# Two feed-forwards that normalise their own input, with the row moments taken one stage earlier and the output stored by tile

**Profile.** One profiled execution on the slowest core, in us unless ns is written; L12 is line 12 of the kernel. 1 busy time (PEld: TensorE's weight loads), 2 busy tenths in 40 slices (PEclk: granted clock), 3 DMA queues, 4 the chain that ended last, 5 costly groups with the idle time before them and its releaser, 6 DMA issues. The chain is left out here.

```text
span 3107.7 us, 52027 instructions
## 1 busy us (share of the span) xinstructions
PE 2933.2 (94%) x16052; PEld 2356.7 (76%) x16052; DVE 1948.6 (63%) x3124; ACT 1610.8 (52%) x3107; POOL 1260.9 (41%) x975
## 2 busy tenths in 40 slices
PE   5999999999979869999999999999999999999698
PEld 5888888888768747777777777777777777777586
DVE  5666556665644237678667676766776676776441
ACT  3565556555622155565565565566556555655220
POOL 3334334432211234445445444444544454454211
PEclk9999999999989989999999999999999999999899
DMA  1000000000011011221121131122122111211111
GB/s 68 35 34 20 13 34 34 20 13 34 1 48 39 23 56 55 60 68 44 42 83 39 32 90 53 28 74 62 32 59 62 57 49 49 83 39 32 41 46 50
DMA packets 73147, 139.89 MB, mean 45 GB/s; under 512 B 13328, under 2 KB 14608, under 8 KB 71888
## 3 DMA queue, kind: packets, MB, share of 16 engines
q1 hardware_dynamic: 72912, 137.08, 14.5%
HBM read 134.16 MB, written 2.10 MB: 44 GB/s over the span
## 5 line engine op out<-in xcount | busy, mean ns | idle before, releaser
L1041 POOL TENSOR_TENSOR mx_w_lo<-mx_raw,mx_w_hi 128x512 fp32r<-128x512 f32 x291 | 378.9, 1305 | 467.0 <-ACT mx_w_hi L1129 467.0
L366 POOL TENSOR_TENSOR at_by_cos<-at_by_cos,at_by_sin 128x512 f32<-128x512 f32 x80 | 103.3, 1291 | 351.3 <-DVE at_by_sin L509 351.3
L91 PE MATMUL mx_O<-mx_o_hi,mx_u_lo 128*128 128x512 f32 x520 | 218.6, 420 | 12.7 <-POOL mx_u_lo L1031 12.7
L1031 POOL TENSOR_TENSOR mx_u_lo<-mx_u,mx_u_hi 128x512 fp32r<-128x512 f32 x130 | 170.7, 1320 | 97.4 <-ACT mx_u_hi L1121 97.2
L598 ACT ACTIVATE at_prob<-at_score,rope_rows 128x512 f32<-128x512 f32 (+3 forms) x256 | 131.4, 526 | 149.8 <-DVE rope_rows L528 149.8
L93 PE MATMUL mx_O<-mx_o_hi,mx_u_hi 128*128 128x512 f32 x520 | 204.3, 393 | 0.0
L92 PE MATMUL mx_O<-mx_o_lo,mx_u_hi 128*128 128x512 f32 x520 | 204.1, 393 | 0.0
L1595 DVE TENSOR_TENSOR mx_pairs<-mx_A,mx_cb 128x512 f32<-128x512 f32 x256 | 164.3, 683 | 59.4 <-ACT mx_A L1206 39.8
L1129 ACT ACTIVATE mx_w_hi<-mx_raw 128x512 fp32r<-128x512 f32 x291 | 178.1, 624 | 40.5 <-PE mx_A L93 21.9
L1560 DVE SCALAR_TENSOR_TENSOR mx_acc<-mx_A,mx_conv_s,mx_acc 128x511 f32<-128x511 f32 (+2 forms) x192 | 143.3, 747 | 84.4 <-ACT mx_acc L1160 79.9
L1068 POOL TENSOR_TENSOR mx_grown<-mx_grown,mx_skipT 128x512 f32<-128x512 f32 x96 | 120.4, 1275 | 156.1 <-DVE mx_grown L1603 156.1
(11 more groups left out here) (236 smaller groups left out, 8776.2 us busy)
## 6 DMA issues: line engine op xcount, KB each, us to landing
mx_raw<-in_w_mix SPq DMA_DIRECT2D x355, 256.0 KB, 2.6
rope_stage<-in_w_qkv SPq DMA_DIRECT2D x8, 1536.0 KB, 6.7
f_raw<-in_L_gu SPq DMA_DIRECT2D x20, 512.0 KB, 3.4
rope_stage<-in_w_o SPq DMA_DIRECT2D x8, 1024.0 KB, 5.3
f_d_raw<-in_L_d SPq DMA_DIRECT2D x20, 256.0 KB, 3.3
tables_signs<-mx_parts SPq DMA_DIRECT2D x192, 4.0 KB, 1.8
keep_resid<-in_x SPq DMA_DIRECT2D x1, 2048.0 KB, 8.3
out<-keep_resid SPq DMA_DIRECT2D x1, 2048.0 KB, 7.1
```

Of the source, the lines that this page charges most:

```text
L91: pe.matmul(out, w_lo, x_hi, start=first, stop=False, **kw)
L1031: pool.tensor_tensor(u_lo[:, m], u[:, m], u_hi[:, m].bitcast(F32), ALU.subtract)\
L1041: pool.tensor_tensor(w_lo[:, n % WS], raw[:, at], w_hi[:, n % WS].bitcast(F32), ALU.subtract)\
```

**Old kernel.**

| | before |
|---|---|
| median of 3 runs | 3112.92 us (3111.08 to 3114.32) |
| the profiled execution | 3109.45 us, span 3107.7 us, mean granted clock 0.98 |
| PE busy | 2933.2 us (94%) |
| DVE busy | 1948.6 us (63%) |
| ACT busy | 1610.8 us (52%) |
| POOL busy | 1260.9 us (41%) |
| transfers | 139.89 MB, mean 45 GB/s |

**Reference program.**

```python
def _layernorm(x, axis=-1, eps=1e-05):
    m = jnp.mean(x, axis=axis, keepdims=True)
    v = jnp.var(x, axis=axis, keepdims=True)
    return (x - m) / jnp.sqrt(v + eps)

def _L0_ffn_ref(x, W_gate, W_up, W_down):      # D_MODEL 512, D_FF 1376; _L1_ffn_ref is the same
    up = jnp.einsum('td,fd->tf', xf, W_up)
    gate = jax.nn.silu(jnp.einsum('td,fd->tf', xf, W_gate))
    h = gate * up
    y = jnp.einsum('tf,df->td', h, W_down)
...
    x = x + _L0_attn_ref(_layernorm(x, axis=-1), ...)   # 32 heads, causal, rotary
    x = x + _L0_ffn_ref(_layernorm(x, axis=-1), ...)
    x = x + _L1_attn_ref(_layernorm(x, axis=-1), ...)   # a state-space mixer, 128 heads
    x = x + _L1_ffn_ref(_layernorm(x, axis=-1), ...)
```

**Modification.** A class `Norm` holds the steps of a norm. Each feed-forward runs its own norm inside its scope: its first two weight tiles are loaded from the scope's start, the first one in two parts (gate and up columns), and the first gate product starts when four of the eight token tiles are turned; the other four are turned behind it. Row moments of the last three norms are taken by the stage in front (attention's last round, the first feed-forward, the mixer's last stage), each tile right behind its residual add; the first norm takes them itself, tile by tile, and now with one root for all eight tiles instead of two for four each. In the mixer's last stage the two small matmuls for the sum of squares move from behind the output product into its middle. The down product keeps its order for weight tiles 0 to 6; the last four run token tile by token tile, behind one wait for all 11 splits. The output is stored by tile behind each add, and the store's scope is gone. The loops over weight tiles are written out.

```diff
--- before.py
+++ after.py
...
+def row_moments(dve, keep, stats, t, done):
+    dve.bn_stats(stats, keep["resid"][:, t, :]).then_inc(done, 1)
+    dve.wait_ge(done, t + 1)
+    return dve.bn_aggr(keep["meanvar"][:, t, :], stats)
+class Norm:
...
+        self.keep, self.normed, self.banks = keep, normed, banks
+        self.eps_done, self.rstd_done = s.sem("eps"), s.sem("rstd")
+        self.normed_done, self.turned_done = s.sem("normed"), s.sem("turned")
+        self.hi_done, self.lo_done = s.sem("n_hi"), s.sem("n_lo")
...
+    def add_eps(self, dve):
+        var = self.keep["meanvar"][:, :, 1]
+        dve.tensor_scalar(var, var, LN_EPS, None, ALU.add).then_inc(self.eps_done, 1)
+    def root(self, pool):
+        pool.wait_ge(self.eps_done, 1)
+        pool.tensor_tensor(self.keep["rstd"][:], self.keep["meanvar"][:, :, 1], self.keep["half"][:],
+                           ALU.pow).then_inc(self.rstd_done, 1)
+    def normalise(self, dve, t):
+        if t == 0:
+            dve.wait_ge(self.rstd_done, 1)
+        dve.tensor_scalar(self.normed(t), self.keep["resid"][:, t, :], self.keep["meanvar"][:, t, 0:1],
+                          self.keep["rstd"][:, t:t + 1], ALU.subtract, ALU.mult).then_inc(self.normed_done, 1)
+    def turn(self, pe, t):
+        pe.wait_ge(self.normed_done, t + 1)
+        if t >= 4:
+            pe.wait_ge(self.lo_done, t - 3)
+        for j in range(KT):
+            last = pe.transpose(self.banks[t % 4][:, j * P:(j + 1) * P], self.normed(t)[:, j * P:(j + 1) * P],
+                                self.keep["ident"][:])
+        last.then_inc(self.turned_done, 1)
+    def high(self, act, t):
+        act.wait_ge(self.turned_done, t + 1)
+        act.activation(self.tile("xT_hi", t), self.quad(t), ACT.Copy).then_inc(self.hi_done, 1)
+    def low(self, dve, t):
+        dve.wait_ge(self.hi_done, t + 1)
+        dve.tensor_tensor(self.tile("xT_lo", t), self.quad(t), self.tile("xT_hi", t).bitcast(F32),
+                          ALU.subtract).then_inc(self.lo_done, 1)
+def layernorm(nc, keep, tag, fresh):
...
+        normed, stats = s.sb("normed", [P, TT, HID]), s.sb("stats", [P, TT, 6])
+        stats_done, moments_done = s.sem("stats"), s.sem("moments")
...
+        norm = Norm(s, keep, lambda t: normed[:, t, :], turned)
...
+            if fresh:
+                for t in range(TT):
+                    row_moments(dve, keep, stats[:, t, :], t, stats_done).then_inc(moments_done, 1)
+                dve.wait_ge(moments_done, TT)
+            norm.add_eps(dve)
+            for t in range(TT):
+                norm.normalise(dve, t)
+            for t in range(TT):
+                norm.low(dve, t)
...
+            norm.root(pool)
...
+                norm.turn(pe, t)
...
+                norm.high(act, t)
...
                     elif kind == "W":
                         t = ST * b + idx
                         dve.tensor_tensor(resid[:, t, :], bank[:], resid[:, t, :], ALU.add).then_inc(ring_free, 1)
+                        if last:
+                            dve.wait_ge(ring_free, RING + x.use + 1)
+                            row_moments(dve, keep, stage[:, 0, 6 * t:6 * t + 6], t, stats_done)
...
             def last_stage(w):
-                out(w, 0, 0, MT)
+                out(w, 0, 0, MT // 2)
                 pe.wait_ge(q["sq_sum"], 2 * NC * (BATCH * GROUPS + 1) + 2)
                 pe.matmul(T[:, 2 * P:2 * P + 1], square_sum[:, 0], ones[:, 0:1], start=True, stop=False)
                 pe.matmul(T[:, 2 * P:2 * P + 1], square_sum[:, 1], ones[:, 0:1], start=False, stop=True)\
                   .then_inc(q["ss"], 1)
+                out(w, 0, MT // 2, MT)
...
             def last_stage(w):
                 sum_squares(w, 0, 0)
                 sum_squares(w, 0, 1)
+                w.gone("out_done")
+                w.gone("x_late")
+                w.gone("new_full")
+                for t in range(ST):
+                    row_moments(dve, keep, x_late[:, 6 * t:6 * t + 6], t, stats_done)
                 mean(w, 0)
+                for t in range(ST, TT - 1):
+                    row_moments(dve, keep, x_late[:, 6 * t:6 * t + 6], t, stats_done)
                 add_out(w, 0)
+                w.need("out_done", 1)
+                row_moments(dve, keep, x_late[:, 6 * TT - 6:6 * TT], TT - 1, stats_done)
...
-def feed_forward(nc, keep, tag, w_gu, w_gu_tail, w_d, w_d_tail):
+def feed_forward(nc, keep, tag, w_gu, w_gu_tail, w_d, w_d_tail, out=None):
...
+        stats, stats_done = s.sb("stats", [P, TT, 6]), s.sem("stats")
...
+        def normed(t):
+            return d_raw[:, t - ST, :] if t >= ST else (gate, h)[t // 2][:, t % 2, :]
+        norm = Norm(s, keep, normed, bank[4:8])
...
+        def cols(f):
+            return P if f < FT - 1 else F_TAIL
+        def parts(f):
+            w = 2 * cols(f)
+            return [slice(0, P), slice(P, w)] if f == 0 else [slice(0, w)]
+        def split_count(f, part=0):
+            return part + 1 if f == 0 else f + 2
...
+            for f in range(FT):
+                m, slot = cols(f), f % 2
+                if f >= 2:
+                    sp.wait_ge(lo_done, split_count(f - 2, 1))
+                for n, w in enumerate(parts(f)):
+                    src = w_gu[f * P:(f + 1) * P, :, w] if m == P else w_gu_tail[:, :, w]
+                    sp.dma_start(raw[:, slot, :, w], src).then_inc(up_loaded if n else loaded[slot], 16)
+            sp.wait_ge(norm.turned_done, TT)
...
+            if out is not None:
+                for t in range(TT):
+                    sp.wait_ge(added, t + 1)
+                    sp.dma_start(out[t * P:(t + 1) * P, :], resid[:, t, :]).then_inc(stored, 16)
+                sp.wait_ge(stored, 16 * TT)
...
+            norm.root(pool)
+            for f in range(FT):
+                for n, w in enumerate(parts(f)):
+                    pool.wait_ge(hi_done, split_count(f, n))
+                    pool.tensor_tensor(w_lo[:, f % 2, :, w], raw[:, f % 2, :, w], w_hi[:, f % 2, :, w].bitcast(F32),
+                                       ALU.subtract).then_inc(lo_done, 1)
...
+            def split(f, n=0):
+                w = parts(f)[n]
+                act.wait_ge(up_loaded if n else loaded[f % 2], 16 * (f // 2 + 1))
+                if f >= 2:
+                    act.wait_ge(up_full, BATCH * (f - 1))
+                act.activation(w_hi[:, f % 2, :, w], raw[:, f % 2, :, w], ACT.Copy).then_inc(hi_done, 1)
...
+            norm.high(act, 0)
+            norm.high(act, 1)
+            split(0, 0)
+            norm.high(act, 2)
+            norm.high(act, 3)
+            split(0, 1)
+            for t in range(ST, TT):
+                norm.high(act, t)
+            for f in range(FT):
+                if f + 1 < FT:
+                    split(f + 1)
+                silu(f)
...
+            def gate_or_up(f, b, g):
+                m, slot = cols(f), f % 2
+                if b == 0:
+                    pe.wait_ge(lo_done, split_count(f, g))
+                if f and g == 0:
+                    pe.wait_ge(bank_free, BATCH * (f - 1) + b + 1)
...
+                mm.then_inc(up_full if g else gate_full, 1)
...
+            for t in range(ST):
+                norm.turn(pe, t)
+            pe.wait_ge(norm.lo_done, ST)
+            gate_or_up(0, 0, 0)
+            for t in range(ST, TT):
+                norm.turn(pe, t)
+            gate_or_up(0, 0, 1)
+            pe.wait_ge(norm.lo_done, TT)
+            gate_or_up(0, 1, 0)
+            gate_or_up(0, 1, 1)
+            for f in range(1, FT):
                 for b in range(BATCH):
-                    toks = slice(b * SEQ, (b + 1) * SEQ)
-                    pe.wait_ge(bank_free, BATCH + BATCH * f + b - 1)
-                    for g, full in ((0, gate_full), (1, up_full)):
-                        for k in range(KT):
-                            mm = product(pe, bank[2 * b + g][0:m, :], w_hi[:, slot, k, g * m:(g + 1) * m],
-                                         w_lo[:, slot, k, g * m:(g + 1) * m], xT_hi[:, k, toks], xT_lo[:, k, toks],
-                                         k == 0, k == KT - 1)
...
-            for k in range(FT):
-                n = down_rows(k)
+                    gate_or_up(f, b, 0)
+                    gate_or_up(f, b, 1)
+            for k in range(FT - DR):
                 pe.wait_ge(d_lo_done, k + 1)
                 if k == 0:
-                    pe.wait_ge(bank_free, BATCH + BATCH * FT)
-                pe.wait_ge(h_lo_done, BATCH + BATCH * (k + 1))
+                    pe.wait_ge(bank_free, BATCH * FT)
+                pe.wait_ge(h_lo_done, BATCH * (k + 1))
                 for t in range(TT):
-                    tok = slice(t * P, (t + 1) * P)
-                    mm = product(pe, bank[t][:], hT_hi[0:n, k, tok], hT_lo[0:n, k, tok],
-                                 d_hi[0:n, k % DR, :], d_lo[0:n, k % DR, :], k == 0, k == FT - 1)
-                    if k == FT - 1:
-                        mm.then_inc(out_full, 1)
```

(121 more changed lines are left out.)

22 lines of the change are left out of this document (4 added, 18 removed).

**Estimate beforehand.** PE was busy 94% of the span, so its waits around norms and at the end counted. Terms 22.6 + 1.0 + 3.0 - 2.8 - 4.6 + 4.7 = 23.9 us saved gave 3089 us, between 3081 and 3098.

**After the run.** Change in run time: -0.75%.

| | before | changed |
|---|---|---|
| median | 3112.73 us (3111.08 to 3114.32, 4 runs) | 3087.62 us (3087.03 to 3091.84, 4 runs) |
| span of the profiled execution | 3107.7 us | 3085.3 us |
| PE busy | 2933.2 us (94%) | 2937.7 us (95%) |
| granted clock, mean | 0.98 | 0.984 |

The ratio is 0.9925, 95% interval 0.9912 to 0.9939: 25.1 us faster by the medians, 22.4 us by the spans. PE's busy time is 4.5 us higher, so all of the gain is time in which PE had waited.

What follows compares the result with a forecast made beforehand.

Steps and rivals of the forecast that it cites:

- The norms of the feed-forwards: Both feed-forwards' norms, up to PE's first product: 22.7 us shrinks by 11.3 us each, twice, 22.6 us saved.
- The path from adding epsilon to the first product: Feed-forward norm: epsilon and root 1.6 us, normalising 0.6, four turned tiles 3.7, last halves about 1.7; 7.6 us.
- The turning of the other four tiles: Feed-forward norm: turning four more tiles now stands in PE's stream, costing about 2.7 us.
- The moments in front: Moments are taken before the norm's barrier, at the price of about 1.1 us for the last tile.
- The third norm: First turned tile came after 6.3 us; now needs 2.2 and 1.1 in front, so 3.0 us saved.
- The first norm: It waits for all moments and then the root: 2.8 us lost.
- The mixer's end: The mixer's earlier sum of squares gives about 1 us more saved.
- The down product: PE waits for all splits before weight tile 7: 2.3 us lost in each feed-forward, twice 4.6 us.
- the way to a slower kernel: Down product's stall drops PE's clock; 96 matmuls take 19 us more in both feed-forwards, about 3127 us; slower, chance 0.03.
- The end: After the last add, 8.6 us for one 2 MB transfer becomes 3.9 with the last tile alone: 4.7 us saved.

**Why the sum came out near, and where its terms were off.**

The main cause of the 25 us is that the two feed-forwards begin their first product 14 us sooner after the residual add in front: 24.7 us became 10.5 in the first, 24.4 became 10.4 in the second. Two parts make it, and both were shown by undoing them. With the weights waiting for the norm and the product for all eight tiles the kernel took 3105.4 us, 17.8 more than the 3087.6 of the changed kernel; with the row moments of three norms back on the path it took 3106.0, 18.4 more. The second figure includes 5.1 us in the norm in front of the mixer. The two don't have to add up to 25: both kernels keep what the change loses elsewhere, 9.7 us in the down products and 3.0 us in the first norm. They also differ from the kernel before in the norm itself, which there had its root split in two and hid one half behind moments.

The forecast was 3089 us, and 3087.6 was measured. It was near partly by luck, because misses cancelled: the down products lost 5.1 us more than forecast, and the norms of the feed-forwards gained 4.2 and the end 0.9 more. The steps below are read from one execution of each kernel, whose spans lie 22.4 us apart, where the medians lie 25.1 apart. Step by step, by the traces:

- **The norms of the feed-forwards, 22.6 us forecast: 26.8 measured (12.1 and 14.7).** The path from adding epsilon to the first product was forecast at 7.6 us, and the changed kernel took 7.6 (871.96 to 879.58), though two of its parts were off and cancelled: epsilon and the root for all eight tiles took 1.9 us instead of 1.6, the last high and low half 1.4 instead of 1.7. The turning of the other four tiles was priced at 2.7 us, about what it took in the kernel before (2.76 us from 877.17, more than half of it at a granted clock of 0.50); between products at the full clock it took 1.67 (884.04 to 885.71). And the second feed-forward starts at the full granted clock. Busy time in the second feed-forward by window, the first 12 products before and after the change (window, its length, busy us and counts of PE, weight load, DVE, ACT and POOL, granted clock, DMA share, GB/s):

```profile
2914.60:2919.90 5.30, 5.27 (x12) 4.13 (x13) 0.00 (x0) 1.33 (x2) 2.38 (x1) 0.50 0.55 185
```

```profile
2894.40:2897.30 2.90, 2.85 (x12) 2.32 (x13) 2.80 (x4) 0.00 (x0) 1.15 (x1) 1.00 0.23 47
```

The granted clock is 0.50 in the first (1.2 GHz) and 1.00 in the second (2.4 GHz), 2.4 us for the same 12 matmuls. PE had idled 9.9 us ahead of the first window and 1.4 ahead of the second. In the first feed-forward the idle time was 1.4 us as well and the product still began at the low clock, so this part of the gain is not one to count on. The Trainium skill, "TensorE: Matmul & The Clock Gate", section "What's actually happening", says that a gate in front of the array passes half or all of the pulses of a 2.4 GHz clock, by how busy PE has been; the two levels are in the rows above.

- **The overlap's two halves.** With the weights early but all eight tiles turned first the kernel took 3096.6 us: the start on four tiles is worth 9.0 us by the medians, 10.7 by the stretches of the trace from the add in front to the end of the gate and up products. The early weights are worth the rest, 8.8 us by the medians and 9.0 by the stretches. The forecast had taken them together.

- **The moments in front, 1.1 us for the last tile forecast: 0.95 measured.** The last tile's moments end 1.64 us after its add began where the add alone took 0.69. Behind attention's earlier adds they cost nothing: from the first add of the last round to the last one it took 43.7 us before and 43.8 after, since DVE idles 2.03 us between those adds in the kernel before.

- **The third norm, 3.0 us forecast: 2.4.** The first tile was turned 2.8 us sooner and not 3.0, as the root for all eight tiles took 1.64 us where the second half's took 1.32. The other 0.4 us went behind that, where turning the last four tiles took 3.0 us instead of 2.4.

- **The first norm, 2.8 us forecast to be lost: 3.0 lost** up to attention's first product. A further 1.0 us in attention is within what that stretch varies by between executions, so it isn't laid to the change.

- **The mixer's end, 1 us forecast: 1.4** over the whole stretch of tables and mixer. That stretch starts with 14 matmuls at the low clock instead of 9, about 1 us lost, and it took between 1795.2 and 1796.3 us in the kernels that keep this part of the change, so the size is known to about half a us only. No run took this part back alone.

- **The down product, 4.6 us forecast to be lost: 9.7 lost. This step of the sum failed.** The stall was foreseen and its size was right, 4.8 us for the 4.6 forecast: with weight tile 7 back in the old order, so that the last split runs under its products, the down products took 2.4 us less in the second feed-forward and 3.9 in the first. Two things were left out of the sum. First, the granted clock fell behind the stall, which the forecast had named as the way to a slower kernel but put at nothing in its sum. It fell in one of the two feed-forwards, and 8 matmuls ran up to 0.43 us apart instead of 0.23, 1.5 us. The stall and the first of them (duration in the second column, 0.39 us at the full clock):

```profile
1045.58 0.50 PE L91 MATMUL f_bank<-f_d_hi,f_hT_lo 128*128 128x512 f32 x1 [2.11 <-POOL f_d_lo L1840]
...
1047.23 0.63 PE L91 MATMUL f_bank<-f_d_hi,f_hT_lo 128*128 128x512 f32 x1
1047.66 0.63 PE L92 MATMUL f_bank<-f_d_lo,f_hT_hi 128*128 128x512 f32 x1
1048.09 0.63 PE L93 MATMUL f_bank<-f_d_hi,f_hT_hi 128*128 128x512 f32 x1
```

The low clock is the mechanism that would have made the kernel slower, had it held for all 96 matmuls behind the stall in both feed-forwards; it held for 8 in one. Second, the 264 matmuls of each down product started on average 0.2335 us apart instead of 0.227, all along and without any stall to be seen. The cause is the 192-byte buffer of the moments, allocated in front of the down weights. With that buffer padded to 512 bytes, the pace came back (134 matmuls in 30 us, not 130) and the down products took 1.6 us less each beyond the clock's part. Sum: 2 x 2.4 + 1.5 + 2 x 1.7 = 9.7 us.

- **The end, 4.7 us forecast: 5.6.** A tile's transfer landed in 2.0 us (median) where all of the output took 7.1, and the store's scope of its own, 0.8 us from the last add to the issue, is gone.

The down product by token tile, with the stall that it brings, gained nothing: with all of it in the old order and the rest of the change kept, the kernel took 3087.2 us against 3087.6. As changed it saves 1.8 us where moments follow each add, since DVE then needs 1.52 us a tile while the old order ends all eight within 5 us, and it loses 2.4 us in the feed-forward whose adds are followed by stores alone. The stores kept up in either order. Without the stall the new order does pay: with the last three weight tiles by token tile and tile 7 in the old order the kernel took 3080.9 us, 6.3 less than with all of it in the old order, and the trace puts 5.7 us of that in the first feed-forward.

The two remedies, tile 7 in the old order (3080.9 us) and the padded buffer (3083.2 us), were not put together in one kernel. The padding moved the raw down weights and both halves at once. The slow pace did not need the splits of the raw weights, as it went on after the last one (0.2336 us), and it was the same for matmuls that read the low half and for those that read the high half (0.233 and 0.233 to 0.234), so both seem to pay; no run moved one alone. What other offsets than 192 bytes do is open.

**What to carry to other kernels.**

Where a barrier stands between a norm and a product, look at what the first product waits for and bring each of its inputs forward on its own: here starting on half the tokens and loading the weights meanwhile were worth about the same, and the moments taken behind the adds were nearly free, because DVE had idle time between them. When the loops of a product are exchanged for its last part, follow the buffer ring: the last slot's refill may now stand in front of PE instead of under it. A new small buffer in a list of allocations moves all that come behind it, so put it last or pad it, and compare the spacing of equal matmuls before and after.

**What the runs showed of the hardware.**

- Matmuls of 512 columns ran every 0.2335 us on average when their moving operand began 192 bytes past a multiple of 512 in its partition, as the sizes of the buffers allocated in front of it give, and every 0.227 us at a multiple of 512, both at the full granted clock. The times of ACT's and POOL's splits of the same buffers hardly changed (0.632 and 0.632 us, 1.293 and 1.290 us). The Trainium skill, "SBUF — State Buffer", section "Operand start alignment", lets an operand start at any multiple of its element size; the trace agrees that such a place is legal, and shows that it has a price on PE.
- At the low clock equal matmuls started 0.427 us apart (880.17, 880.60, 881.03). The Trainium skill, "TensorE: Matmul & The Clock Gate", section "Wait — 56ns, not 53.3ns?", gives 426.7 ns for 512 columns at the low clock and 215.7 ns at the high one. The trace bears out the first; at the high clock these products, each behind a weight load of its own, ran 227 ns apart, and there the measurement decides.
- A stop of PE of 2.11 us, after 40 us without one, was followed, a few matmuls later, by 8 matmuls at the low clock (granted clock 0.50) in one feed-forward and by none in the other, in the same execution. Five of the kernels measured had this stop, the changed one and four that kept its down product's order, and its ten places were followed by the low clock five times, as the length of the down product tells (66.5 us or 65.0, with the padded buffer 63.4 twice), with the same code, so the code alone doesn't decide it.
